# Steps of routing and of dense chunks dealt out by stage loads, and the dense preparation put into two units

## The edit

Batch 0's preparation keeps four units (`PREP_FIRST`). In the later batches the preparation of the next dense heads takes two units rather than four and starts at unit 8 rather than 5 (in the last batch, which has no preparation, the rest of its dense heads ends at unit 6 rather than 5). More of the dense steps are left to the batch that uses them (48 rather than 33 in the middle batches). The counts of routing and dense steps per unit are no longer even: each stage of the tower has a load on DVE and on PE, and `fill` gives a unit as many steps as bring it to a common level (1.65 for a routing step on DVE, 2.7 for a dense step on PE). A routing step is put into each preparation unit, and 31 of them ahead of it. The tower's own pace and all arithmetic stay.

```diff
-PREP_UNITS = 4
-DENSE_AT = [None, 7] + [5] * (B - 2)
-DENSE_REST = [None, 56, 38] + [33] * (B - 3)
+PREP_FIRST, PREP_UNITS = 4, 2
+DENSE_AT = [None] + [8] * (B - 2) + [6]
+DENSE_REST = [None, 60, 52] + [48] * (B - 4) + [38]
+ROUTE_LOAD, CHUNK_LOAD = 1.65, 2.7
...
+ROUTES_FREE = NORM_STEPS + 4
...
+            def loads(stages, units, k):
+
+                steps = [(stage[1], stage[k]) for stage in stages for _ in range(stage[0])]
+                at, total, found = 0, sum(w for w, _ in steps), [0.0] * units
+                for w, load in steps:
+                    found[int(at * units / total)] += load
+                    at += w
+                return found
+
+            def fill(steps, load, each):
+
+                low, high = min(load), max(load) + steps * each
+                for _ in range(50):
+                    level = (low + high) / 2
+                    room = [max(0.0, level - x) / each for x in load]
+                    low, high = (low, level) if sum(room) > steps else (level, high)
+                done, found = 0.0, []
+                for x in room:
+                    found.append(round(done + x) - round(done))
+                    done += x
+                found[-1] += steps - sum(found)
                 return found
...
-            turn = lambda i: (ATTEND_STEPS, 22 + 6 * i)
-            halves = [(SOFTPLUS_STEPS, 20), (NST + 2, 29)]
-            weights = [turn(3), (GATES_STEPS, 28), *halves, turn(0), *halves,
-                       (OUT_STEPS, 20), turn(1), (EXPERTS_STEPS, 30), turn(2)]
+
+            turn = lambda i: (ATTEND_STEPS, 22 + 6 * i, 0.3 + 0.05 * i, 0.9 + 0.5 * i)
+            halves = lambda more: [(SOFTPLUS_STEPS, 20, 1.8, 0.4), (NST + 2, 29, 2.4 + more, 1.8)]
+            weights = [turn(3), (GATES_STEPS, 28, 1.2, 0.9), *halves(0.5), turn(0), *halves(0.0),
+                       (OUT_STEPS, 20, 0.2, 1.1), turn(1), (EXPERTS_STEPS, 30, 1.1, 2.2), turn(2)]
+            tower_dve, tower_pe = (loads(weights, UNITS, k) for k in (2, 3))
+
+            def route_fill(b):
+
+                at, to = DENSE_AT[b], DENSE_AT[b] + PREP_UNITS
+                return (fill(ROUTE_STEPS + ROUTES_FREE, tower_dve[:at], ROUTE_LOAD) + [1] * PREP_UNITS
+                        + fill(n_routes - ROUTES_FREE - PREP_UNITS, tower_dve[to:], ROUTE_LOAD))
 
             def dense_lines(b):
                 at, n = DENSE_AT[b], DENSE_STEPS - DENSE_REST[b + 1] - DENSE_PREP
-                return ((dense(b, DENSE_STEPS - DENSE_REST[b], DENSE_STEPS), evenly(DENSE_REST[b], at) + [0] * (UNITS - at)),
+                to = at + PREP_UNITS
+                return ((dense(b, DENSE_STEPS - DENSE_REST[b], DENSE_STEPS),
+                         fill(DENSE_REST[b], tower_pe[:at], CHUNK_LOAD) + [0] * (UNITS - at)),
                         (dense(b + 1, 0, DENSE_STEPS - DENSE_REST[b + 1]),
-                         [0] * at + evenly(DENSE_PREP, PREP_UNITS) + evenly(n, UNITS - at - PREP_UNITS)))
+                         [0] * at + evenly(DENSE_PREP, PREP_UNITS) + fill(n, tower_pe[to:], CHUNK_LOAD)))
 
             for b in range(1, B - 2):
-                at = DENSE_AT[b]
-                batch(b, (tower(b), paced(weights, UNITS)),
-                      (routing(b), evenly(ROUTE_STEPS, at) + evenly(ROUTES_PREP, PREP_UNITS)
-                       + evenly(n_routes - ROUTES_PREP, UNITS - at - PREP_UNITS)),
-                      *dense_lines(b))
+                batch(b, (tower(b), paced(weights, UNITS)), (routing(b), route_fill(b)), *dense_lines(b))
```

More of the change, by code:

```diff
@@ L415, in paced @@
             def paced(stages, units):
-                weights = [w for steps, w in stages for _ in range(steps)]
+                weights = [stage[1] for stage in stages for _ in range(stage[0])]
                 at, found = 0, [0] * units
@@ L483, in schedule @@
                   (many(route_norm(2), *(route_tile(t) for t in range(2 * TPB, 3 * TPB - 1))),
-                   [0] * at + evenly(ROUTES_PREP, PREP_UNITS) + evenly(n_routes - ROUTES_PREP, UNITS0 - at - PREP_UNITS)),
+                   [0] * at + evenly(ROUTES_PREP, PREP_FIRST) + evenly(n_routes - ROUTES_PREP, UNITS0 - at - PREP_FIRST)),
                   (dense(1, 0, DENSE_STEPS - DENSE_REST[1]),
-                   [0] * at + evenly(DENSE_PREP, PREP_UNITS)
-                   + evenly(DENSE_STEPS - DENSE_REST[1] - DENSE_PREP, UNITS0 - at - PREP_UNITS)))
+                   [0] * at + evenly(DENSE_PREP, PREP_FIRST)
@@ L488, in schedule @@
+                   + evenly(DENSE_STEPS - DENSE_REST[1] - DENSE_PREP, UNITS0 - at - PREP_FIRST)))
             load_wg(0)
-            turn = lambda i: (ATTEND_STEPS, 22 + 6 * i)
-            halves = [(SOFTPLUS_STEPS, 20), (NST + 2, 29)]
-            weights = [turn(3), (GATES_STEPS, 28), *halves, turn(0), *halves,
-                       (OUT_STEPS, 20), turn(1), (EXPERTS_STEPS, 30), turn(2)]
+            turn = lambda i: (ATTEND_STEPS, 22 + 6 * i, 0.3 + 0.05 * i, 0.9 + 0.5 * i)
+            halves = lambda more: [(SOFTPLUS_STEPS, 20, 1.8, 0.4), (NST + 2, 29, 2.4 + more, 1.8)]
```

## What the kernel has to compute

```python
h = tok(...)                                      # Fourier features, small MLP
h = h + attn(layernorm(h))
# memory layer: per head the best 16 of 64 x 64 keys, softmax over them,
# k and v as weighted sums of table rows, then causal attention
index = idx0[..., :, None] + idx1[..., None, :]
final_scores, pk_idx = top_k(score, 16)
k = einsum('bnhk,bnhkd->bnhd', softmax(final_scores), keys_table[ind])
v = einsum('bnhk,bnhkd->bnhd', softmax(final_scores), values_table[ind])
h = h + attention(q, k, v) @ Wo
# selective scan in both directions over 512 tokens, 16 states
h_t = h_(t-1) * exp(dt_t * A) + (dt_t * u_t) * B_t;  y_t = sum_n h_t * C_t
h = h + concat(y_f * silu(z_f), y_b * silu(z_b)) @ W_out.T
h = h + experts(layernorm(h))                     # best 2 of 8
```

## Baseline

| what | value |
|---|---|
| time, median of 3 (lowest to highest) | 4781.43 us (4780.59 to 4782.23) |
| the profiled execution: time, span | 4780.51 us, 4778.7 us |
| PE busy | 3856.7 us (81%) |
| DVE busy | 3044.5 us (64%) |
| ACT busy | 2537.7 us (53%) |
| POOL busy | 2832.3 us (59%) |
| mean granted clock of TensorE | 0.880 |
| one gather on GpSimd (L641), 16 in a unit | 1022 ns |
| one-hot multiply (L1688), 24 from 2182 to 2702 us | 688 ns each |
| scan (L1805) on DVE, 32 from 2182 to 2702 us | 1225 ns each |
| mean granted clock in 26 us slices: 2182 to 2338 us | 0.70 to 0.80 |
| the same: 2338 to 2702 us | 0.87 to 1.00 |

### One profiled run, no edit

One profiled execution on the slowest core, in us unless ns is written; L12 is line 12 of the kernel. 1 busy time (PEld: TensorE's weight loads), 2 busy tenths in 40 slices (PEclk: granted clock), 3 DMA queues, 4 the chain that ended last, 5 costly groups with the idle time before them and its releaser, 6 DMA issues.

```text
span 4778.7 us, 62226 instructions
## 1 busy us (share of the span) xinstructions
PE 3856.7 (81%) x16937; PEld 2255.6 (47%) x17165; DVE 3044.5 (64%) x10688; ACT 2537.7 (53%) x6593; POOL 2832.3 (59%) x2774
## 2 busy tenths in 40 slices
PE   4698889998589958996789768995899689976756
PEld 3344445454445534563455444553456345644522
DVE  4476665347875598658875688559865873265265
ACT  1344444566366736674466636673667456754421
POOL 1277675467555656666566647675666667777600
PEclk9899889999699979998899879997899789988666
DMA  1011111122122212221122212221222212211200
GB/s 25 17 51 49 44 48 44 43 68 67 36 50 65 65 36 53 58 74 49 43 60 68 61 31 61 68 66 36 51 58 74 51 49 67 75 48 49 55 1 1
DMA packets 286870, 240.45 MB, mean 50 GB/s; under 512 B 237281, under 2 KB 237953, under 8 KB 286530
## 3 DMA queue, kind: packets, MB, share of 16 engines
q0 software_dynamic: 88064, 180.53, 14.8%
q1 hardware_dynamic: 190018, 46.55, 4.4%
q10 hardware_dynamic: 8448, 9.44, 0.6%
HBM read 235.25 MB, written 1.05 MB: 49 GB/s over the span
## 4 chain that ended last, share of the span: by engine, by line
PE 51%; DVE 29%; ACT 7%; DVEq 5%; issue 5%; POOL 3%; ACTq 0%; DMA 0%; POOLq 0%
PE bank L845 9%; PE bank L835 7%; PE bank L751 6%; DVE mwork L1805 5%; PE bank L713 4%; PE bank L701 4%; DVE mwork L1811 3%; PE bank L888 3%; ACT rows L1130 3%; POOL rows L641 3%; PE bank L837 2%; PE bank L827 2%; PE bank L901 2%; DVE xzg L1759 2%; DVEq L1803 2%
## 5 line engine op out<-in xcount | busy, mean ns | idle before, releaser
L641 POOL DMA_INDIRECT rows<-in_kv_table,ids_now x2752 | 2812.0, 1022 | 1626.3 <-issue 987.2
L1130 ACT ACTIVATE rows<-rows,w_ring 128x128 f32<-128x128 f32 x2752 | 871.9, 397 | 39.6 <-DMA rows<-in_kv_table,ids_now 37.1
L845 PE MATMUL bank<-weight,tab 128*128 128x512 f32 x1344 | 701.1, 604 | 10.5 <-ACT weight L1188 9.9
L835 PE MATMUL bank<-part,pick 128*128 128x512 bf16 x1872 | 538.5, 391 | 62.1 <-ACT weight L1188 51.2
L1188 ACT ACTIVATE weight<-bank 128x512 f32<-128x512 f32 x672 | 398.6, 593 | 310.6 <-PE bank L837 304.9
L751 PEld LDWEIGHTS bank<-rows,idf 128*128 128x128 f32 x3264 | 439.2, 213 | 132.5 <-DVE rows L1511 68.9
L751 PE MATMUL bank<-rows,idf 128*128 128x128 f32 x3264 | 446.3, 298 | 66.9 <-DVE rows L1511 63.2
L1182 ACT ACTIVATE away<-bank,away_from 128x512 bf16<-128x512 f32 x672 | 460.5, 685 | 5.7 <-remote 5.0
L1283 ACT ACTIVATE mwork<-dt,negA 128x512 f32<-128x512 f32 x256 | 184.4, 721 | 498.6 <-DVE mwork L1805 437.6
L1705 DVE TENSOR_REDUCE negmax<-bank 128x1 f32<-128x128 f32 (+3 forms) x256 | 123.2, 489 | 366.7 <-PE bank L889 360.3
L978 PE MATMUL bank<-mwork,idf 128*128 128x512 f32 x512 | 317.7, 708 | 42.8 <-DVE mwork L1811 41.5
(11 more groups left out here) (307 smaller groups left out, 6386.0 us busy)
## 6 DMA issues: line engine op xcount, KB each, us to landing
rows<-in_kv_table,ids_now POOLq DMA_INDIRECT x2752
tab<-in_kv_table SPq DMA_DIRECT2D x672, 64.0 KB
mwork<-in_W_gT ACTq DMA_DIRECT2D x8, 1024.0 KB
out<-h ACTq DMA_DIRECT2D x8, 128.0 KB
xzg<-in_ids_by_feature SPq DMA_DIRECT2D x1, 512.0 KB, 3.7
eW<-in_L_ffn_W SPq DMA_DIRECT2D x2, 256.0 KB
wqpk<-in_L_ffn_Wq_pk SPq DMA_DIRECT2D x2, 128.0 KB
wq<-in_L_ffn_Wq SPq DMA_DIRECT2D x2, 128.0 KB
```

The costliest lines, as they stand in the source:

```text
L641: pool.indirect_dma_start(rows[:, slot, k, :], None, A["kv_table"], bass.IndirectOffsetOnAxis(ap=ids_now[:, parity, c:c + 1], axis=0),).th ...
L835: mm(bank[2][:, :], pick[:, CHUNK * c:CHUNK * c + CHUNK], part[:, h, i, :], start=(i == 0), stop=False)
L845: mm(bank[3][:, :], tab[:, g % TABS, c % PER_TAB, :], weight[:, c % 2, :], start=(c == 0), stop=(c == CHUNKS - 1)).then_inc(acc_ps, 1)
L1130: last = ac(rows[:, slot, k, :], rows[:, slot, k, :], ACT.Copy, scale=w_ring[:, t % RING, c:c + 1])
```

## Expected

DVE was taken to bound the preparation, PE the rest; 67 us of preparation plus 415 us made a 482 us batch, 38 less; five batches save 190 us, sixth and ends perhaps 20: 4570 us, 80% range 4480 to 4690.

## Measured

Change in run time: -3.8%.

The changed kernel takes 4601.16 us (median of 4, 4598.93 to 4601.36), the kernel before beside it 4781.01 us. The ratio is 0.9624, 95% interval 0.9607 to 0.9641: 180 us or 3.8% faster. The instructions and the arithmetic are the same; their order differs.

A forecast was written before the change was run, and what follows sets the result against it.

The forecast's parts named there:

- Direction and size: Whole kernel: 4570 us, 80% range 4480 to 4690, with chances faster 0.87, same 0.05, slower 0.08.
- A middle batch: One full batch, recurring every 520 us before: about 482 us after the change, 38 less.
- The preparation after the change: Two preparation units: twelve chained rank steps of about 4.5 us, 54 us; with splits and attention some 67 us.
- The first scan direction, once freed: First scan direction: would look like the second, where PE reaches 22.9 and DVE 22.4 of 26 us.
- The term that was mis-sized in a middle batch: Middle batch: preparation some 67 us with PE busy about 38, then 382 us of PE work at 92%, 415 us.
- Spreading the dense steps over 18 units: Outside the two preparation units of a batch: the change spreads dense steps over 18 units; no separate size given.
- the clock term: PE's remaining work in a middle batch: some 10 us won back by a higher clock.
- The sixth batch and the ends: Sixth batch, without its routing, and the kernel's ends: perhaps 20 us more saved, beyond 190 from five full batches.
- The preparation before: Middle batch before the change: preparation about 156 us for four units, the other sixteen 364 us, near 23 each.
- TensorE is the limit everywhere outside the preparation: Middle batch before the change: outside the preparation PE is the limit, busy up to 25.9 of 26 us.
- a gain that the prediction named in half a sentence: Scan stages: the change keeps the routing away from the scan; no size given.
- The forecast rival: Preparation: one-hot tile's single copy makes packed rank steps hold up PE, 110 us; kernel near 4950 us; slower: chance 0.08.

## Looking back

### Why the prediction was right, and which terms it mis-sized

The words used here: a batch is one of eight sequences, worked off in twenty units (32 in batch 0). In each batch the selective scan runs in two directions, one after the other; each of its 16 states takes three VectorE steps, the first of which is a product that TensorE waits for. The preparation of the dense heads counts ranks in twelve rank steps, each with four one-hot operations on VectorE and a sum of them on TensorE. Routing steps are a top-16 search on VectorE; dense steps are mainly matmuls.

The main cause of the 180 us: other VectorE work was taken out of the two scan directions, in which it had held up TensorE. In batch 4, TensorE's wait for the scan's first product fell from 31.7 to 3.9 us, as its idle time fell by 18 to 29 us and the batch from 518.8 to 487.7 us; batches 1 to 5 all show it, 26 to 33 us before and 2 to 4 after. TensorE's next matmul waits for that product, and stands still while one-hot operations of 0.69 us each or routing steps go ahead of it: of the 31.7 us, VectorE spent 10.4 on the preparation and 2.4 on routing, beside 8.0 on the product itself. VectorE's instructions run in the order of their queue (the Trainium skill, "TensorE: Matmul & The Clock Gate", section "Architectural detail: the array is 16× 32×32, not 1× 128×128", calls DVE strictly first in, first out; the traces fit that, since only the order was changed and the wait fell from 31.7 to 3.9 us).

Two parts of the change did this, one for each direction, at about equal worth:

- The preparation moved from the first direction onto the attention of the first tile, the stage between the two directions, packed into two units, with more dense steps left to the next batch. With this alone the kernel took 4688.1 us, 92 less; the wait around the first direction fell from 26.2 to 8.0 us, but that around the second rose from 5.5 to 20.0 us, where more routing steps ran than before. With routing by load added to it, and nothing else, that wait went to 0.5 us.
- Routing steps by VectorE's load. With this alone the kernel took 4686.6 us, 96 less than the 4782.9 us of the kernel before beside it; the wait around the second direction went to nothing, and that around the first stayed at 25.9 us.

Both without the third part, dense steps by TensorE's load, gave 4573.4 us, so the third part gave back 28 us of the 207. With the preparation at its old place, in four units beside the first direction, and routing by load, the third part saved about 23 us instead (4663.8 against 4686.6 us): its worth hangs on the rest of the schedule.

Point by point:

- Direction and size: 4570 us was forecast, within 4480 to 4690; 4601 came. A middle batch was put at 482 us and took 487.7 (batch 4), so 31 us less instead of 38. Five such batches were to give 190 us and gave 172.
- The preparation after the change, a chain of twelve rank steps of about 4.5 us, 54 us: right. From the first one-hot operation to the end of the last it takes 54.2 us in batch 4, with VectorE and TensorE waiting for each other 12.1 and 16.3 us over the batch.
- The first scan direction, once freed, would look like the second had: right. Its four units (2577.3 to 2673.95 us) take 96.65 us with TensorE busy 85.35 us, or 23.0 in 26 us, where 22.9 was forecast; VectorE is busy 20.7 in 26 us, somewhat less than the forecast 22.4.
- The term that was mis-sized in a middle batch: two preparation units of 67 us with TensorE busy 38 us, and then 382 us of its work at a busy share of 92%, 415 us. Cut at the nearest folds, the two units took 67.3 us with TensorE busy 46.3 us, and the rest 420.4 us with 377.3 us busy, a share of 90%. So its work of 423.5 us was near the forecast 420, and TensorE's idle time outside the preparation was 43 us rather than 33.
- Spreading the dense steps over 18 units was taken as pure gain, together with some 10 us of TensorE's busy time won back by a higher clock, and the dealing out of these steps by load got no price of its own. Of the clock term the traces show 2.0 us (425.5 to 423.5), or up to 13 with the matmul records that the trace before lacks, so the size of this term isn't settled. Some of it is there: the scan's 64 sums over its states, all of them in both traces, went from 715 to 630 ns in the mean. With the dense steps even, the same two other parts brought TensorE to 412.0 us, 13.5 less than before in two traces that lack about as many records (27 and 33): a gain of that size was there, and dealing out the dense steps by load took at least 3 us of it away. Over the kernel, dealing them out by load rather than evenly cost 28 us. That this is near the 31 us by which the forecast was missed is in part chance: with even dense steps batches 1 to 5 gave 207 us, not the 190 that were forecast, and the sixth batch and the ends 5, not 20.
- The sixth batch and the ends were to give perhaps 20 us: they gave 8. Batch 6 took 480.0 us, 1.7 longer than before. The new numbers of steps left over give it 118 dense steps instead of 108 (48 + 70 against 33 + 75), which the prediction didn't add up. With the ten steps given to the last batch, batch 6 took 467.3 us, but the last batch took 410.2 instead of 393.8, and the whole was unchanged at 4601.6 us. So the ten steps explain 12.7 us, and moving them wins nothing. Even then batch 6 gains only 11 us. Its second direction already took 87.3 us before, where batch 4's took 104.2; it runs no routing there.
- The preparation before was read as 156 us for four units, with 23 us for each other unit. By the folds the four units took 120 to 129 us, as one cuts, and the others near 25 us each; the scan's own work ahead of and behind the preparation looks the same in slices of 26 us. The forecast survived this, since its sum used only TensorE's work over the batch.
- That TensorE is the limit everywhere outside the preparation was too coarse. The second direction had TensorE busy 90.9 of 104.2 us and waiting 5.5 us for the scan's product. With nothing but routing by load, that stretch took 88.9 us with TensorE busy 86.8 us, a gain that the prediction named in half a sentence and did not price; the units behind it, where the routing steps went, took 9 us more.
- The forecast rival, that rank steps packed into two units would hold everything up for 110 us and the fuller units take 25 us each, didn't come about: the two units took 67.3 us. (By its own terms it adds up to 560 us a batch and some 4980 us in all, not 4950.) The packing does have a price, the mutual waits above, but less than what it freed.

### What to carry to other kernels

Where several streams share an in-order engine, look for the stage in which another engine waits for each result of that engine, and put the other streams beside a stage that hardly needs it; read this from the waits of the second engine, stage by stage, not from the mean loads. When steps are dealt out afresh, add up how many each batch then holds, and test each rule of dealing by itself: here two rules took about 2% off each, and the third gave 0.6% back at the final place although it had helped at the old one. A chain that is packed into fewer units may leave both its engines idle in turn and still pay, if what it leaves behind then runs undisturbed.

### What the runs showed of the hardware

TensorE's busy time is not a constant of the work. The same matmuls of batch 4 kept it busy for 425.5 us before, 423.5 after, 412.0 with even dense steps and 413.8 with the preparation in two units on the scan, at mean granted clocks of 0.88, 0.90, 0.91 and 0.92. Of these four traces only that of the changed kernel has all 1999 records of the batch; the others lack 27 to 33, at most 8 to 11 us, and these three, which lack about as many, still differ by 13.5 us among themselves. The granted clock is a part of it: of the scan's 64 sums over its states (128x512, f32), all recorded in the four traces, 14 took over 1 us before, four after, none with even dense steps and 16 with the preparation on the scan, around a median of 592 ns; the means are 715, 630, 595 and 719 ns. So the schedule also sets which matmuls fall into the stretches of the lower clock: the last of these kernels has the longest sums and yet one of the two lowest busy times.
